# Scales and zeros of a 4-bit weight matrix: broadcast by the load, in place of one-hot products

### Which function is being tuned?

```python
# layer 0: x = x + ffn(cond(x));  then layer 1 (SwiGLU with adapters, Sinkhorn mixing)
def cond(x, W, b, A, B, slot):                      # x: (64, 32, 512)
    return x @ W.T + b + (x @ A[slot]) @ B[slot] * 2.0     # rank 16, one slot per batch row

def ffn(x, channel_scale, qweight, q_perm, scales, zeros, bias):
    x = (x * channel_scale)[..., q_perm]
    wq = (qweight[:, :, None] >> 4 * arange(8)) & 15       # (512, 512) of 4-bit numbers
    s = repeat(scales, 64, axis=1)                         # (512, 8) -> (512, 512)
    z = repeat(zeros, 64, axis=1)
    return x @ (wq * s + z).T + bias
```

### Which lines change?

The host lays `sz` out as 8 rows of 1024 numbers (512 scales, then 512 zeros). Eight loads on SyncE's queue, in the place of one of 32 KB, each read one such row 64 times and write it to the 64 partitions of its group. VectorE multiplies and adds from this SBUF tile and no longer from PSUM, with a semaphore for each of the 4 tiles. `pick`, the three GpSimd instructions that built it, and TensorE's products are gone. The new tile lies where later `o_sb`, `a0g` and part of `b0g` lie.

```diff
@@ -117,8 +117,6 @@
         wb_in = st("wb_in", [P, KT, WB], F32)
         wb16 = st("wb16", [P, 2, KT, WB], F16)
         wq16 = st("wq16", [P, 2, KT, D], F16)
-        sz = st("sz", [2 * KT, 2, D], F32)
-        pick = st("pick", [2 * KT, KT, P], F32)
         a0x = st("a0x", [P, B0, KT * RANK], F32)
         setup.close()
 
@@ -139,6 +137,9 @@
         t0_t = l0("t0_t", [P, 2 * T0, P], F16)
         g16 = l0("g16", [P, 2, KT, D], F16)
         xs = l0("xs", [P, 2, 2, KT, C0], F16)
+        spread = ExitStack()
+        sz = maker(spread)("sz", [P, KT, 2, D], F32)
+        spread.close()
         o_sb = l0("o_sb", [P, 3, C0], F32)
         a0g = l0("a0g", [P, B0, 2, KT * RANK], F16)
         b0g = l0("b0g", [P, 2, T0, D], F16)
@@ -240,10 +241,6 @@
         p_tt = ps("p_tt", [P, 2 * C0], F16)
         psum0.close()
 
-        psum_sz = ExitStack()
-        p_none = ps("p_none", [P, RING - 2, D], stack=psum_sz)
-        p_sz = ps("p_sz", [P, 2, 2, D], stack=psum_sz)
-        psum_sz.close()
 
 
         psum1 = ExitStack()
@@ -262,15 +259,16 @@
                 return sems.enter_context(nc.semaphore(name))
 
 
-            ld_perm, ld_small, ld_slot, ld_q, ld_sz, ld_const = (
-                sem(n) for n in "ld_perm ld_small ld_slot ld_q ld_sz ld_const".split())
+            ld_perm, ld_small, ld_slot, ld_q, ld_const = (
+                sem(n) for n in "ld_perm ld_small ld_slot ld_q ld_const".split())
+            ld_sz = [sem(f"ld_sz{t}") for t in range(KT)]
             ld_wb = [sem(f"ld_wb{t}") for t in range(KT)]
             ld_x = [sem(f"ld_x{c}") for c in range(N0)]
             ld_stage = [sem(f"ld_stage{b}") for b in range(STAGES)]
 
-            consts, z_ready, pick_ready = sem("consts"), sem("z_ready"), sem("pick_ready")
-            scales, sz_ps, deq, wq_hi, wq_lo, wb_hi, wb_lo = (
-                sem(n) for n in "scales sz_ps deq wq_hi wq_lo wb_hi wb_lo".split())
+            consts, z_ready = sem("consts"), sem("z_ready")
+            scales, deq, wq_hi, wq_lo, wb_hi, wb_lo = (
+                sem(n) for n in "scales deq wq_hi wq_lo wb_hi wb_lo".split())
             g_ps, g_hi, g_lo, bm_ps, bm_hi, bm_lo = (sem(n) for n in "g_ps g_hi g_lo bm_ps bm_hi bm_lo".split())
             c_ps, c_done, rows_up = sem("c_ps"), sem("c_done"), sem("rows_up")
 
@@ -397,7 +395,10 @@
                                      ).then_inc(wr_tab[k % 4], 16)
 
                 sp.dma_start(perm_i[:], a["perm"]).then_inc(ld_perm, 16)
-                sp.dma_start(sz[:], a["sz"]).then_inc(ld_sz, 16)
+                for t in range(KT):
+                    for h in range(2):
+                        sp.dma_start(sz[64 * h:64 * h + 64, t].rearrange("p s n -> p (s n)"),
+                                     a["sz"][2 * t + h:2 * t + h + 1, :].broadcast_to([64, 2 * D])).then_inc(ld_sz[t], 16)
                 sp.dma_start(slot0[:], a["slot0"]).then_inc(ld_slot, 16)
                 for h in range(QUAD):
                     sp.dma_start(quad_slot[SEQ * h:SEQ * h + SEQ, :],
@@ -506,13 +507,6 @@
             @block.gpsimd
             def _(pool):
                 pool.iota(shift4[:], [[0, 1]], base=0, channel_multiplier=4).then_inc(consts, 1)
-                pool.memset(pick[:], 1.0).then_inc(pick_ready, 1)
-                pool.wait_ge(pick_ready, 1)
-                pool.affine_select(out=pick[:], in_=pick[:], compare_op=ALU.is_ge, fill=0.0, base=0,
-                                   pattern=[[P, KT], [1, P]], channel_multiplier=-64).then_inc(pick_ready, 1)
-                pool.wait_ge(pick_ready, 2)
-                pool.affine_select(out=pick[:], in_=pick[:], compare_op=ALU.is_ge, fill=0.0, base=63,
-                                   pattern=[[-P, KT], [-1, P]], channel_multiplier=64).then_inc(pick_ready, 1)
                 pool.wait_ge(ld_perm, 16)
                 for t in range(KT):
                     pool.indirect_dma_start(
@@ -1144,10 +1138,10 @@
                     nc.vector.tensor_scalar(q[:, t, :], q[:, t, :], shift[:, 0:1].bitcast(U32), 15,
                                             ALU.logical_shift_right, ALU.bitwise_and).then_inc(deq, 1)
                     dve.wait_ge(deq, 3 * t + 1)
-                    dve.wait_ge(sz_ps, t + 1)
-                    nc.vector.tensor_tensor(sc[:, t, :], q[:, t, :], p_sz[:, t % 2, 0, :], ALU.mult).then_inc(deq, 1)
+                    dve.wait_ge(ld_sz[t], 2 * 16)
+                    nc.vector.tensor_tensor(sc[:, t, :], q[:, t, :], sz[:, t, 0, :], ALU.mult).then_inc(deq, 1)
                     dve.wait_ge(deq, 3 * t + 2)
-                    nc.vector.tensor_tensor(sc[:, t, :], sc[:, t, :], p_sz[:, t % 2, 1, :], ALU.add).then_inc(deq, 1)
+                    nc.vector.tensor_tensor(sc[:, t, :], sc[:, t, :], sz[:, t, 1, :], ALU.add).then_inc(deq, 1)
 
                 def wq_low(t):
                     dve.wait_ge(wq_hi, t + 1)
@@ -1470,13 +1464,6 @@
                                 t0_s[:, h, 4 * t:4 * t + 4, :, :].rearrange("p b r d -> p (b r d)"), ident16[:])
                     mm.then_inc(tt_ps, 1)
 
-                def scales_zeros(t):
-
-                    wait(pe, deq, 3 * (t - 1))
-                    for n in range(2):
-                        mm = nc.tensor.matmul(p_sz[:, t % 2, n, :], pick[:, t, :], sz[:, n, :], start=True, stop=True)
-                    mm.then_inc(sz_ps, 1)
-
                 def folded(k, column):
 
                     for n, (sw, sq) in enumerate(PASSES):
@@ -1510,10 +1497,6 @@
                                                   start=False, stop=True, skip_group_check=True)
                     mm.then_inc(o_ps, 1)
 
-                pe.wait_ge(pick_ready, 3)
-                pe.wait_ge(ld_sz, 16)
-                for t in range(KT):
-                    scales_zeros(t)
                 for k in range(KT):
                     pe.wait_ge(wq_lo, k + 1)
                     pe.wait_ge(wb_lo, k + 1)
@@ -1631,7 +1614,7 @@
         "a0": slots_a(get("L0_cond_lora_As"), SLOTS0, KT).reshape(P, SLOTS0 * KT * RANK),
         "qT": get("L0_ffn_qweight").T,
         "perm": columns(get("L0_ffn_q_perm")),
-        "sz": np.stack([get("L0_ffn_scales").T, get("L0_ffn_zeros").T], 1),
+        "sz": np.concatenate([get("L0_ffn_scales").T, get("L0_ffn_zeros").T], 1),
         "fbias": columns(get("L0_ffn_bias")),
         "wgT": get("L1_cond_W_gate").T,
         "wuT": get("L1_cond_W_up").T,
```

### What does the profiler show before the change?

How to read it: one execution, slowest core, us unless ns; L and a number is a source line. 1 busy time by engine, 2 the same in 40 slices (tenths; PEclk the granted TensorE clock), 3 DMA queues, 4 the chain that set the end, 5 groups by cost and what they waited for, 6 DMA issues and landing times. The chain is left out here.

```text
span 677.4 us, 17081 instructions
## 1 busy us (share of the span) xinstructions
PE 613.2 (91%) x5346; PEld 433.1 (64%) x5346; DVE 468.9 (69%) x2321; ACT 291.0 (43%) x671; POOL 171.4 (25%) x231
## 2 busy tenths in 40 slices
PE   6999679699999999999989999989999998899208
PEld 2345445597797698599679769849968975343003
DVE  4775686024063068948948857984996896999996
ACT  2366466244432343153144234324314323999218
POOL 5569895131032032013004103201300420000000
PEclk9999679899999999999999999999999997799758
DMA  7869975754423622722632452362273357011002
GB/s 283 308 242 325 332 239 129 183 154 111 117 54 86 188 52 58 199 63 67 163 99 60 108 158 53 74 184 62 63 164 82 79 174 249 17 47 63 31 0 93
DMA packets 70997, 88.27 MB, mean 130 GB/s; under 512 B 42493, under 2 KB 49789, under 8 KB 70789
## 3 DMA queue, kind: packets, MB, share of 16 engines
q1 hardware_dynamic: 65988, 76.38, 39.6%
q0 software_dynamic: 1664, 5.61, 2.7%
q10 hardware_dynamic: 3264, 5.24, 2.4%
HBM read 69.32 MB, written 17.89 MB: 129 GB/s over the span
## 5 line engine op out<-in xcount | busy, mean ns | idle before, releaser
L610 POOL TENSOR_TENSOR acts<-prod,acts 128x256 f16<-128x256 f32 (+1 forms) x88 | 61.1, 698 | 343.9 <-ACT acts L663 343.8
L1379 PE MATMUL p_y<-wd,acts 128*128 128x512 f16 (+1 forms) x528 | 119.0, 379 | 0.0
L1001 DVE TENSOR_TENSOR hr<-hr,inv 128x48 f32<-128x48 f32 (+1 forms) x588 | 106.8, 222 | 0.0
L1319 PE MATMUL p_gu<-xs,wg 128*128 128x256 f16 (+1 forms) x768 | 95.6, 275 | 9.2 <-DMA bg<-b_tab 5.2
L1000 DVE RECIPROCAL inv<-sums 128x12 f32<-128x12 f32 (+1 forms) x588 | 98.2, 208 | 0.0
L998 DVE TENSOR_REDUCE sums<-hr 128x12 f32<-128x48 f32 (+1 forms) x588 | 97.4, 206 | 0.9 <-DVE hr L1001 0.4
L1092 DVE SCALAR_TENSOR_TENSOR prod<-p_gu,sil 128x256 f32<-128x256 f32 x64 | 27.2, 425 | 99.9 <-ACT sil L708 96.7
L1319 PE MATMUL p_gu<-xs,wu 128*128 128x256 f16 (+1 forms) x768 | 94.5, 273 | 0.0
L1319 PEld LDWEIGHTS p_gu<-xs,wg 128*128 128x128 f16 (+1 forms) x768 | 74.4, 102 | 18.5 <-issue 10.5
L1379 PEld LDWEIGHTS p_y<-wd,acts 128*128 128x128 f16 (+1 forms) x528 | 50.3, 98 | 55.2
L1584 PE MATMUL p_y<-term,ident 128*128 128x512 f32 x104 | 56.0, 663 | 31.4 <-ACT term L887 30.9
(11 more groups left out here) (174 smaller groups left out, 890.4 us busy)
## 6 DMA issues: line engine op xcount, KB each, us to landing
bg<-b_tab SPq DMA_DIRECT2D x60, 344.0 KB, 4.8
ad<-a_tab SPq DMA_DIRECT2D x64, 88.0 KB, 2.3
ag<-a_tab SPq DMA_DIRECT2D x72, 64.0 KB, 2.3
xT<-in_xT SPq DMA_DIRECT2D x4, 1024.0 KB, 8.2
bd<-b_tab SPq DMA_DIRECT2D x64, 64.0 KB, 2.4
base_tok<-base_sb SPq DMA_DIRECT2D x14, 256.0 KB, 4.6
stage<-in_b1t SPq DMA_DIRECT2D x4, 816.0 KB, 11.2
b_tab<-tab_out SPq DMA_DIRECT2D x8, 408.0 KB, 9.7
```

What stands on the lines that cost most here:

```text
L610: pool.tensor_tensor(acts[0:m, 1, f, :], prod[0:m, (par * FT + f) % 2, :], acts[0:m, 0, f, :], ALU.subtract).then_inc(act_lo, 1)
L1001: yield nc.vector.tensor_tensor(h, h, inv[:, tiles].unsqueeze(3 if rows else 2).broadcast_to(shape), ALU.mult)
L1319: nc.tensor.matmul(slot[0:m, tab, :], w[:, sw, i, f * P:f * P + m], xs1[:, par, sx, i, :], start=(k == 0 and i == 0), stop=(k == 2 and i = ...
L1379: nc.tensor.matmul(p_y[:, t, :], acts[0:m, sx, i, t * P:(t + 1) * P], wd[0:m, sw, i, :], start=(i == 0 and k == 0), stop=False)
```

### How long did it take before?

| what | value |
|---|---|
| median of 3 runs | 681.18 us (680.53 to 686.52) |
| the profiled execution's own time | 678.98 us |
| its span in the trace | 677.4 us |
| mean granted TensorE clock | 0.952 |
| busy: PE, VectorE, ScalarE, GpSimd | 613.2, 468.9, 291.0, 171.4 us |
| chain that ended last, share of the span | VectorE 18%, PE 3%, ScalarE 1% |

### What happened to the run time?

New time over old: 1.0193, so slower.

The changed kernel takes 694.95 us (median of 4 runs, 693.28 to 697.65) against 681.28 us: a ratio of 1.0193, with a 95% interval of 1.0158 to 1.0228. That is slower by some 13 us. The profiled execution took 694.39 us, with a span of 692.8 us (677.4 us before). The profiled execution of the kernel before was one of its fastest (678.98 us), so the two traces lie 15.4 us apart and the medians 13.7 us.

A forecast was written before the change was run, and what follows sets the result against it. VectorE's wait for packed weights and TensorE's in-order products bound the stage, GpSimd's adapter chain the rest; folding's gain and loss cancel, the chain's 3.5 us delay leaves some 3: 681.2 + 3 = 684.2 us, 8 in 10 between 679.5 and 689.

The forecast's parts named there:

- TensorE could start folding 3.4 us earlier without the products: TensorE before layer 0's folding products: with the one-hot products removed, they could start at 16.75 us, not 20.15, 3.4 us earlier.
- For TensorE's folding the gain and the later weights cancel: TensorE's folding products: 3.4 us won by removing the one-hot products, 3 to 4 us lost to later weights.
- The adapters come later and move the end of layer 0: GpSimd's copies and gathers, from 20.93 us, start later; through ScalarE and TensorE this moves layer 0's end and all after.
- Weights and adapters land 3 to 4 us later, and some 3 us are left at the end: DMA: eight loads, 2.10 MB, priced at 5.3 us, partly in gaps; landing 3 to 4 us later, some 3 at the end.
- Of the delay somewhat less than all arrives: From GpSimd's chain in layer 0 to the kernel's end: of 3.5 us delay, some 3 us arrive.

### Why was the prediction wrong: the chain was named, its delay was mis-sized?

The main cause of the slowdown is this: the eight loads put 2.1 MB ahead of the adapters of layer 0, GpSimd's copies of the adapters start 9.5 us later (30.41 us against 20.93 us), and GpSimd's chain, which ScalarE and TensorE wait for, carries that to the start of layer 1 (its first gate product), 11.5 us later (136.88 us against 125.34 us). With the loads added to the old kernel and the products kept, the time was 695.29 us, that of the changed kernel (694.95 us). With no load added and only the load of the adapters moved back in the queue, so that the first copy came at 30.14 us, layer 1 began at 136.60 us and the kernel was slower by 1.30% (0.92 to 1.68), which is 8.0 us of the 13.7 us that the change costs; no run places the rest.

Point by point:

- *TensorE could start folding 3.4 us earlier without the products.* It did, by 3.7 us, where neither products nor loads were left. The prediction had the end of layer 0 set by GpSimd's chain, which this does not reach, and that held: the kernel without both was 0.23% slower (interval -0.03 to 0.49), with 4.16 us of new waiting for GpSimd's gathers.
- *For TensorE's folding the gain and the later weights cancel.* Nearly: the weights were unpacked 5.3 us later, and folding started 1.5 us later. The runs give no sign that this mattered. In a kernel without products and loads whose weights were unpacked at 16.33 us but whose adapters came early, the time did not move (0.14%, -0.14 to 0.41).
- *The adapters come later and move the end of layer 0.* Right as a mechanism, with the waits to see in the timeline of the changed kernel: ScalarE waits 5.70 us for the first of the four batches of adapters that GpSimd copies, for which it did not wait before, and 2.37 us for the third (0.23 us before).
- *Weights and adapters land 3 to 4 us later, and some 3 us are left at the end.* This is the step that failed: the weights came 5.3 us and the adapters 9.5 us later, and 13.7 us were left. The prediction priced the loads by the 4 KB rows of GpSimd's gather of the other weights, 5.3 us of sixteen engines, and let a part of that fall into gaps. There were hardly gaps: in the kernel before, the queues held 81% of the engines from 2.7 to 9 us and 96% from 9 to 14 us, which leaves some 1.4 us in all. And beside the new loads everything became slower: from 9 to 14 us the engines moved 249 GB/s in place of 376, and a row of the gather cost 0.259 us in place of 0.144. The adapters were hit twice. SyncE issued their load 5.3 us later, because it waits for the packed weights first (15.76 us against 10.47 us), and it then took 13.6 us to land in place of 9.4: 5.3 + 4.2 = 9.5 us. When it was issued, the gather had not ended: it held 54% of the engines from 14 to 18 us and 61% from 18 to 22 us, where before all but one of its rows were through by 14 us.
- *Of the delay somewhat less than all arrives.* In the two traces somewhat more did: 9.5 us became 11.5 us at the start of layer 1. Where the 2 us come from is not shown, and a part may be the difference between executions: without products and loads, with the adapters as before or early, layer 1 began at 127.42 and 128.19 us in kernels that took as long as the kernel before, and against these the changed kernel is 8.7 to 9.5 us late. TensorE's clock cost time on the way. From 45.5 to 53 us TensorE was busy for 1.64 us: ScalarE had waited for GpSimd until 44.17 us, and TensorE then waited 4.91 us for VectorE's last split of the folded matrix g. From 53 to 62 us the granted clock was 0.65 on average, so a good part at the lower of its two levels (1.2 GHz), and the 24 products from 53.24 us took 8.29 us. Before, at a granted clock of 1.00, they took 5.35 us. But these 2.9 us are not shown to reach the end: the 24 products behind them began 61.82 - 53.07 = 8.75 us later than before, and ScalarE's wait for the third batch of adapters ended 10.9 us later than before, with GpSimd.

The windows of the changed kernel (busy us and instructions of PE, PEld, DVE, ACT, POOL; then granted clock, DMA share, GB/s):

```profile
45.50:53.00 7.50, 1.64 (x49) 1.47 (x48) 7.47 (x9) 4.92 (x6) 5.19 (x10) 0.96 0.51 169
53.00:62.00 9.00, 8.76 (x33) 3.65 (x34) 5.79 (x6) 4.25 (x4) 6.51 (x8) 0.65 0.98 349
```

The Trainium skill, in "DMA: Bandwidth & Descriptors" (section "Issuing engines are not separate DMA queues"), says that transfers started by SyncE, ScalarE and GpSimd run on the same sixteen engines and interleave. The trace agrees: from 9 to 14 us in the changed kernel the three queues held 42.5%, 38.9% and 23.2% of them.

Two things stay open. The first is how much of the loss lies in layer 1, where the code is the same. The spans after its start are 552.1 us before, 555.9 us in the changed kernel, 556.2 us with the added loads and the products kept and 559.3 us with the rows read from places of their own; but 553.3 us with the adapters loaded ahead of the eight loads, and 552.0 us with only the adapters late. Each of them is one execution, and the kernel before alone took from 678.72 to 685.49 us on one chip, so no run shows whether the 4 us and more belong to the loads.

The second is why the new loads slowed the other transfers. Reading 512 rows of their own in place of 8 rows repeated gave the same rate (244 GB/s) and the same time (695.31 us), so the repeated reading is not the reason. Nor is it three full queues as such: with the loads of the adapters and of x, which write all 128 partitions, in place of the eight loads, the engines were as full from 9 to 14 us and moved 324 GB/s. That each of the eight loads writes to only 64 of the 128 partitions was not varied, and neither was the length of their rows.

### What carries over to other kernels?

Spreading a small array by DMA makes it as large as its copies: here 32 KB became 2.1 MB, at a time when the DMA engines are nearly full and everything else waits for its first data. Before adding a load, look for what stands behind it in its queue and follow that to its consumer, and price it by the engines' throughput with the other queues running, not by the rows of a queue that has them alone. Work on an engine that is not what the others wait for, such as the one-hot products here, can cost nothing: without them and without the loads the time was the same (0.23% more, interval -0.03 to 0.49).

### What did the runs show of the hardware?

Full or nearly full DMA engines can differ much in throughput: with the eight loads, the gather and the packed weights together they moved 244 to 250 GB/s from 9 to 14 us, with the adapters and x in place of the eight loads 324 GB/s, and with the gather mostly alone 376 GB/s. With the load of the adapters ahead of the eight loads, the 256 bytes of the list of slots stood behind 3.1 MB in the same queue and held up their reader until 26.60 us, 19 us after they were issued at 7.54 us. The Trainium skill, in "DMA: Bandwidth & Descriptors" (section "Queues, rings and completion order"), says that each DMA engine takes the descriptors of a ring in order. The trace agrees, with those 19 us.
